# The context's block maximum over partitions by TensorE transposes and VectorE instead of GpSimd, and row loads issued ahead of the second store

### What is the reference?

```python
wb = w.reshape(E, N // 128, 128, K // 128, 128)
amax = jnp.max(jnp.abs(wb), axis=(2, 4), keepdims=True)     # context: over rows and columns of a block
safe = jnp.maximum(amax, 1e-6)
q = (wb * (448.0 / safe)).astype(jnp.float8_e4m3fn)
wq = q.astype(jnp.float32) * (safe / 448.0)
...
x = x + jnp.einsum('emk,enk->emn', xq, wq)                  # attention, xq from _layernorm(x)
x = x + ffn(_layernorm(x))                                  # gate, top 6 of 32 experts, shared expert
```

### Which lines change?

The maximum along each partition goes into the first 8 columns of a zeroed 128x128 fp32 tile. TensorE transposes the tile into PSUM, VectorE takes the maximum of each row there and copies it along 128 columns, and TensorE transposes this back, so that each partition has the 8 maxima in PSUM, where VectorE reads them. GpSimd's `all_max` is gone from its order. VectorE takes the context's maximum at the head of a step. SyncE issues the loads of the next input and context tiles ahead of the second store.

```diff
+        ident_f = sb("ident_f", [P, P], F32)
+        max_rows, max_all = sb("max_rows", [P, P], F32), sb("max_all", [P, P], F32)
+        max_one = sb("max_one", [P, 1], F32)
...
+        ps_max = ps_gu[:, 1, 0:2 * P].rearrange("p (a n) -> p a n", a=2)
...
-            def stores(i):
+            def around(i, x=True, ctx=True, cols=True):
                 store_x1(i)
                 if not isinstance(i, int) or i < TT - 1:
                     load_res(i + 1)
+                if x:
+                    load_q(X, i + (LEAD + 1))
+                if ctx:
+                    load_q(CTX, i + (CLEAD + 1))
                 store_x2(i)
-            stores(0)
-            load_q(X, LEAD + 1)
-            load_q(CTX, CLEAD + 1)
+                if cols:
+                    store_xt(i - 1)
...
-            def all_max(c):
-
-                pool.wait_ge(block_max, c + 1)
-                pool.sem_inc(pool_turn, 1)
-                g.partition_all_reduce(amax[:, CTX, :], amax_p[:, CTX, :], P,
-                                       bass.bass_isa.ReduceOp.max).then_inc(block_max_all, 1)
...
+            def turn_max(c):
+                pe.wait_ge(block_max, c + 1)
+                nc.tensor.transpose(ps_max[:, 0, :], max_rows[:, :], ident_f[:, :]).then_inc(max_turned, 1)
+
+            def spread_max(c):
+                pe.wait_ge(max_spread, c + 1)
+                nc.tensor.transpose(ps_max[:, 1, :], max_all[:, :], ident_f[:, :]).then_inc(block_max_all, 1)
...
+            with pe.Fori(0, BT - 1) as c:
+                turn_max(c + 1)
+                spread_max(c + 1)
                 tr_ctx(c)
...
+            def step(i, b, x2=True, ctx=True, ctx_max=True):
+
+                attend(i, b, x2_too=x2)
...
+                if ctx_max:
+                    turn_max(i + CLEAD)
                 tr_q(i + 1)
+                if x2:
                     logits(i - 2)
+                if ctx:
+                    tr_ctx(i + BT)
+                if ctx_max:
+                    spread_max(i + CLEAD)
...
             def ctx_max(c):
                 dve.wait_ge(qin_in[CTX], c * 16 + 16)
-                v.tensor_reduce(amax_p[:, CTX, :], blocks(qin[CTX]), AX.X, ALU.max, apply_absolute_value=True)\
+                v.tensor_reduce(max_rows[:, 0:KH], blocks(qin[CTX]), AX.X, ALU.max, apply_absolute_value=True)\
                     .then_inc(block_max, 1)
+
+            def ctx_spread(c):
+                dve.wait_ge(max_turned, c + 1)
+                v.tensor_reduce(max_one[:, :], ps_max[:, 0, :], AX.X, ALU.max).then_inc(max_step, 1)
+                dve.wait_ge(max_step, c + 1)
+                v.tensor_copy(max_all[:, :], max_one[:, :].to_broadcast([P, P])).then_inc(max_spread, 1)
...
-                    mark(step, v.tensor_scalar(safe[:, kind, :], amax[:, kind, :], eps, None, ALU.max))
+                    found = amax[:, X, :] if kind == X else ps_max[:, 1, 0:KH]
+                    mark(step, v.tensor_scalar(safe[:, kind, :], found, eps, None, ALU.max))
...
             def beside(i, x=True, ctx=True, before=True):
 
+                if ctx:
+                    ctx_max(i + CLEAD)
                 residual(i)
+                if ctx:
+                    ctx_spread(i + CLEAD)
                 if x:
                     x_moments(i + LEAD)
                 x2_scale(i)
                 if x:
                     x_scale(i + LEAD)
-                if ctx:
-                    ctx_max(i + CLEAD)
```

More of the change, by code:

```diff
@@ L223, in build @@
             for n in ("qin_in", "qin_free", "rounded", "unrounded", "deq_ready", "nat_high", "nat_ready"))
+        max_turned, max_step, max_spread = (sem(n) for n in ("max_turned", "max_step", "max_spread"))
         xres_in, block_max, block_max_all, ctr_done, ctr_free = (sem(n) for n in (
@@ L252, in build @@
         side_in = [sem(f"side_in{u}") for u in range(2)]
-        CONSTS = 10
+        CONSTS = 12
         X, CTX = 0, 1
@@ L343, in stores @@
                     load_res(i + 1)
+                if x:
+                    load_q(X, i + (LEAD + 1))
+                if ctx:
+                    load_q(CTX, i + (CLEAD + 1))
                 store_x2(i)
-            stores(0)
-            load_q(X, LEAD + 1)
-            load_q(CTX, CLEAD + 1)
+                if cols:
+                    store_xt(i - 1)
+            around(0, cols=False)
             with sp.Fori(1, TT - CLEAD - 1) as i:
[L350 to L353, removed]
+                around(i)
             with sp.Fori(TT - CLEAD - 1, TT - CLEAD + 1) as i:
-                stores(i)
-                load_q(X, i + (LEAD + 1))
-                store_xt(i - 1)
+                around(i, ctx=False)
             for i in range(TT - CLEAD + 1, TT):
[L359 to L362, removed]
+                around(i, x=i < TT - LEAD - 1, ctx=False)
                 c = STAGES + i - (TT - CLEAD + 1)
@@ L433, in _ @@
             g.memset(group8[:, :], -3.0e38).then_inc(const_ready, 1)
-            pool.wait_ge(pool_step, 2)
+            g.memset(max_rows[:, :], 0.0).then_inc(const_ready, 1)
+            g.memset(ident_f[:, :], 0.0).then_inc(pool_step, 1)
+            pool.wait_ge(pool_step, 3)
+            g.affine_select(out=ident_f[:, :], in_=ident_f[:, :], compare_op=ALU.not_equal, fill=1.0, base=0,
+                            pattern=[[-1, P]], channel_multiplier=1).then_inc(const_ready, 1)
             g.affine_select(out=ident[:, :], in_=ident[:, :], compare_op=ALU.not_equal, fill=1.0, base=0,
@@ L492, in low_of_x2, with beside @@
                 g.tensor_tensor(x2nat[:, 1, :], x2f, x2nat[:, 0, :], ALU.subtract).then_inc(x2_ready, 1)
-            def beside(i, ctx=True, next_ctx=True, x2=True):
+            def beside(i, ctx=True, x2=True):
                 dequantise(X, i + (LEAD - 1))
@@ L498, in beside @@
                     dequantise(CTX, i + (CLEAD - 1))
-                if next_ctx:
-                    all_max(i + CLEAD)
                 low_of_nat(X, i + (LEAD - 1))
@@ L505, in beside @@
                     low_of_x2(i)
-            all_max(0)
-            with pool.Fori(0, BT - 1) as c:
+            with pool.Fori(0, BT) as c:
                 dequantise(CTX, c)
-                all_max(c + 1)
                 low_of_nat(CTX, c)
-            dequantise(CTX, BT - 1)
-            low_of_nat(CTX, BT - 1)
             dequantise(X, 0)
             low_of_nat(X, 0)
-            all_max(BT)
             beside(-1, x2=False)
-            with pool.Fori(0, TT - CLEAD) as i:
+            with pool.Fori(0, TT - CLEAD + 1) as i:
                 beside(i)
-            beside(TT - CLEAD, next_ctx=False)
             for i in range(TT - CLEAD + 1, TT):
                 if i < TT - LEAD + 1:
-                    beside(i, ctx=False, next_ctx=False)
+                    beside(i, ctx=False)
                 else:
@@ L538, in _ @@
             g.memset(zeros, 0.0).then_inc(pool_step, 1)
-            pool.wait_ge(pool_step, 3)
+            pool.wait_ge(pool_step, 4)
             pool.sem_inc(zeros_ready, 1)
@@ L543, in pad_four @@
                 g.tensor_copy(pad_now[:, :], pad_idx[:, ds(q * 4, 4)]).then_inc(pool_step, 1)
-                pool.wait_ge(pool_step, q + 4)
+                pool.wait_ge(pool_step, q + 5)
                 pool.sem_inc(pool_turn, 1)
@@ L562, in _ @@
                                   ).then_inc(pool_step, 1)
-                    pool.wait_ge(pool_step, q * 2 + (u + 4 + E // 4))
+                    pool.wait_ge(pool_step, q * 2 + (u + 5 + E // 4))
                     pool.sem_inc(pool_turn, 1)
@@ L610, in gather @@
                         bounds_check=last_row, oob_is_err=False).then_inc(gat_in[u], 16)
-            step0 = 3 + E // 4 + TT
+            step0 = 4 + E // 4 + TT
             gather(0, 0, step0 + 1)
@@ L680, in logits @@
                 ins.then_inc(logits_done, 1)
-            with pe.Fori(0, BT) as c:
+            turn_max(0)
+            spread_max(0)
+            with pe.Fori(0, BT - 1) as c:
+                turn_max(c + 1)
+                spread_max(c + 1)
                 tr_ctx(c)
+            tr_ctx(BT - 1)
+            turn_max(BT)
+            spread_max(BT)
             tr_q(0)
-            for i in (0, 1):
-                attend(i, 0, x2_too=False)
-                tr_q(i + 1)
[L688 to L693, removed]
-                    logits(i - 2)
-                    if b < B - 1:
-                        tr_ctx(i + BT)
+            def step(i, b, x2=True, ctx=True, ctx_max=True):
+                attend(i, b, x2_too=x2)
+                if isinstance(i, int) and i == 0:
+                    turn_max(BT + 1)
+                    spread_max(BT + 1)
+                if ctx_max:
+                    turn_max(i + CLEAD)
+                tr_q(i + 1)
+                if x2:
+                    logits(i - 2)
+                if ctx:
+                    tr_ctx(i + BT)
+                if ctx_max:
+                    spread_max(i + CLEAD)
+            step(0, 0, x2=False)
+            step(1, 0, x2=False)
```

(14 more changed lines are left out.)

### What does the profiler show before the change?

One profiled execution on the slowest core, in us unless ns is written; L12 is line 12 of the kernel. 1 busy time (PEld: TensorE's weight loads), 2 busy tenths in 40 slices (PEclk: granted clock), 3 DMA queues, 4 the chain that ended last, 5 costly groups with the idle time before them and its releaser, 6 DMA issues.

```text
span 7113.4 us, 89519 instructions
## 1 busy us (share of the span) xinstructions
PE 6460.4 (91%) x32678; PEld 3079.8 (43%) x32679; DVE 1619.6 (23%) x2586; ACT 1032.1 (15%) x1206; POOL 3385.2 (48%) x2190
## 2 busy tenths in 40 slices
PE   0554577999999999999999999999999999999998
PEld 0232333444444444444444444444444444444444
DVE  3555584001111111111111111111111111114555
ACT  1333341111111111111111111111111111110000
POOL 3454575445433555336543464355546446533222
PEclk9777788999999999999999999999999999999999
DMA  1222344998555556555555565555656555649877
GB/s 52 86 99 96 106 150 154 340 336 287 151 137 138 152 153 166 137 137 159 155 152 143 141 166 154 139 152 154 166 141 167 153 141 163 168 117 259 260 257 224
DMA packets 1146756, 1175.21 MB, mean 165 GB/s; under 512 B 867296, under 2 KB 867296, under 8 KB 1146720
## 3 DMA queue, kind: packets, MB, share of 16 engines
q10 hardware_dynamic: 902352, 477.20, 28.5%
q1 hardware_dynamic: 184464, 487.80, 21.0%
q0 software_dynamic: 59904, 209.75, 8.1%
HBM read 647.63 MB, written 327.16 MB: 137 GB/s over the span
## 4 chain that ended last, share of the span: by engine, by line
PE 81%; issue 8%; DMA 4%; POOL 4%; DVE 3%; ACT 0%; SPq 0%; POOLq 0%; ACTq 0%; DVEq 0%
PE ps_gu L636 53%; PE ps_d L636 24%; POOL wts L487 2%; PE ps_d L739 2%; DMA hT<-hid_hl 2%; DMA wts<-in_x 2%; PE ps_d L737 2%; POOL wts L492 1%; POOL wts L478 0%; DVE amax_p L1050 0%; DVE stats_q L1108 0%; DVE wts L1284 0%; POOL wts L480 0%; SPq L321 0%; ACT wts L843 0%
## 5 line engine op out<-in xcount | busy, mean ns | idle before, releaser
L636 PE MATMUL ps_gu<-wts,xT 128*128 128x512 f16 (+1 forms) x19584 | 3929.7, 362 | 9.2 <-DVEq L1324 4.0
L636 PEld LDWEIGHTS ps_gu<-wts,xT 128*128 128x128 f16 x19584 | 1894.8, 98 | 2040.0 <-issue 121.2
L636 PE MATMUL ps_d<-wts,hT 128*128 128x512 f16 x8160 | 1810.5, 380 | 26.8 <-DMA hT<-hid_hl 26.8
L462 POOL TENSOR_SCALAR wts<-stage 128x1408 f16<-128x1408 f32 (+1 forms) x476 | 588.0, 1235 | 2259.9 <-PE ps_d L739 2243.3
L1236 DVE SCALAR_TENSOR_TENSOR hid<-ps_gu,sil 128x704 f32<-128x704 f32 x272 | 242.4, 891 | 4572.7 <-ACT sil L936 4421.4
L465 POOL TENSOR_TENSOR wts<-stage,wts 128x1408 f16<-128x1408 f32 (+1 forms) x476 | 1232.2, 2589 | 39.8
L636 PEld LDWEIGHTS ps_d<-wts,hT 128*128 128x128 f16 x8160 | 799.0, 98 | 980.8 <-DMA hT<-hid_hl 21.1
L463 POOL TENSOR_SCALAR stage<-stage 128x1408 f32<-128x1408 f32 (+1 forms) x476 | 628.6, 1321 | 0.0
L936 ACT ACTIVATE sil<-ps_gu 128x704 f32<-128x704 f32 x272 | 205.9, 757 | 2844.8 <-PE ps_gu L636 2514.1
L958 ACT ACTIVATE dout<-ps_d 128x1024 f32<-128x1024 f32 x240 | 245.6, 1023 | 2176.2 <-DMA xT<-xin 1960.9
L627 PE MATMUL ps_t<-ident,wts 128*128 128x128 f16 x1024 | 88.4, 255 | 362.7 <-POOL wts L487 358.3
(11 more groups left out here) (149 smaller groups left out, 2215.6 us busy)
## 6 DMA issues: line engine op xcount, KB each, us to landing
rows_d<-dout ACTq DMA_DIRECT2D x240, 512.0 KB
xin<-rows_x ACTq DMA_DIRECT2D x211, 512.0 KB, 3.3
stage<-in_L_ffn_w_down SPq DMA_DIRECT2D x384, 256.0 KB, 3.2
stage<-in_L_ffn_w_gate SPq DMA_DIRECT2D x256, 352.0 KB, 3.3
stage<-in_L_ffn_w_up SPq DMA_DIRECT2D x256, 352.0 KB, 3.9
wts<-in_x SPq DMA_DIRECT2D x64, 512.0 KB, 5.6
rows_x<-wts SPq DMA_DIRECT2D x64, 512.0 KB, 3.3
wts<-rows_x SPq DMA_DIRECT2D x64, 512.0 KB, 8.1
```

Of the source, the lines that this page charges most:

```text
L462: g.tensor_scalar(high, raw, WSCALE, 1.0, ALU.mult, ALU.mult).then_inc(conv_step, 1)
L636: ins = nc.tensor.matmul(dst[c], left, right[c], start=(first and a == 0), stop=(last and a == 2))
```

### How long did it take before?

| | before |
|---|---|
| median of 3 runs | 7116.78 us (7114.62 to 7140.23) |
| the profiled execution, its time | 7115.12 us |
| its span in the profile | 7113.4 us |
| busy in the span: TensorE | 6460.4 us (91%) |
| busy: VectorE | 1619.6 us (23%) |
| busy: ScalarE | 1032.1 us (15%) |
| busy: GpSimd | 3385.2 us (48%) |
| mean granted TensorE clock over the span | 0.964 |

### What happened to the run time?

The edit saved 2.7% of the run time.

The changed kernel takes 6951.2 us (median of 4 runs, 6940.44 to 6961.73) against 7120.67 us for the kernel before (4 runs, 7114.62 to 7140.23). The ratio is 0.9734, with a 95% interval of 0.9692 to 0.9776: faster by 2.7%, about half of what was forecast.

A forecast was written before the change was run, and what follows sets the result against it. No engine was taken as full: a loop through the all-reduce and the load behind the store bound each 31.28 us attention step. Savings of 259, 64 and some 12 us summed to 335 us: 6780 us, range 6725 to 6845.

The forecast's parts named there:

- the saving in the steps with context work: Attention phase, steps with context: 20.5 us a step, a saving of 10.8 us on 24 context tiles, 259 us.
- one price of 13.6 us: All-reduce in an attention step: 6.4 us to its result plus 7.2 us before GpSimd's next work, gone with the change.
- the second wait: Attention step: VectorE idle 9.60 us for the load behind the second store, expected to go with the new load order.
- The new way's cost: Two transposes, two small VectorE operations and handovers per step: under 5 us, bounded by 1.21 us each, part beside other work.
- The first eight tiles: Start of the attention phase (12.9 to 158.0 us): from about 18 us a tile to near 10, saving 64 us.
- The floor: Busy time per attention step, 17.0 us on VectorE, 16.4 us on TensorE and GpSimd; new step estimated at 20.5 us.
- The steps without context: Attention steps that have no context work: expected to save some 12 us.
- The feed-forward phase: The feed-forward part of the kernel: expected to stay as it was.
- The way to slower: Attention: context load and TensorE's in-order waits close a 36 us loop, about 7165 us; chance of slower 0.02.

### Why was the prediction right in direction and wrong in size?

The main cause of the outcome: GpSimd's all-reduce over partitions, 13.85 us of GpSimd's time in a step, is gone, and the attention phase got shorter by about 179 us in the profiled executions (first feed-forward product at 947.4 instead of 1126.2 us). With SyncE's new order of loads alone, the all-reduce kept, the kernel took 7092.07 us against 7119.03 us; with everything but that order it took 6957.95 us, the same as the full change within its interval. What cut the saving in half: without the all-reduce GpSimd's subtractions run while VectorE scales, and VectorE's operations wait them out. With these subtractions cut to 8 columns the step (one input tile and one context tile) fell from 26.24 to 20.73 us, and 126 of the 140 us by which the saving in the steps with context work fell short came back. That run takes some of GpSimd's own work away too, but VectorE was the nearly full engine with the whole subtractions (91%) and with the short ones (93%).

- **What bounds the kernel.** The forecast read the 6.4 us up to the all-reduce's result and the 7.2 us behind it as one price of 13.6 us that closes the loop. That was right: with only the order of the loads changed, GpSimd's other pieces stood without a gap around 13.85 us, and the step was 29.61 us instead of 30.94 us. The 9.60 us that VectorE waited for the load behind the store, which the forecast named as the second wait, was thus mostly that same loop seen from VectorE: without it the step fell by 1.33 us.
- **The new way's cost.** Forecast: under 5 us, part of it beside other work. In the first tiles it is 3.2 us, from the end of the maximum along the partitions (50.20 us) to the first use of the result (53.42 us), of which a copy held up by GpSimd is 1.69 us. Right. In the timeline of the changed kernel:

```profile
48.98 1.22 DVE L1072 TENSOR_REDUCE max_rows<-wts 128x8 f32<-128x1024 f32 x1 [0.67 <-DMA wts<-in_ctx]
...
53.42 0.17 DVE L1101 TENSOR_SCALAR safe<-ps_gu 128x8 f32<-128x8 f32 x1 [0.64 <-PE ps_gu L651]
```

- **The first eight tiles.** Forecast: 64 us saved, near 10 us a tile. Measured: 59.2 us, 11.7 us a tile. Near: each tile holds a scaling of 2.08 us (0.17 us at other places) and that copy of about 1.7 us (0.23 us at its shortest).
- **The floor, the step that failed.** The forecast named VectorE as the engine that would bind next, which it was. But it took VectorE's busy time before, 17.0 us of a step, for its floor and put the new step at 20.5 us, which made 259 us over 24 context tiles. Measured: a step of 26.24 us, and 119.5 us. VectorE's busy time became 24.0 us a step (228.28 of 250 us in the changed kernel, times 26.24): the two 128x8 scalings take 1.9 us more each, the product 1.9 us more, and the copy and the row maximum add 1.8 us, together 7.5 us by these rows, where the busy time grew by 7.0 us. Busy time of one engine, read where the other engine was held in the all-reduce, is no floor for a stretch in which both run. With the subtractions out of the way VectorE's busy time was 19.2 us and the step 20.73 us. That this is close to 20.5 us is in part luck: no row was given for the 3.5 us put on top of 17.0 us, and the copy still waited for GpSimd there.
- **What would have shown it.** In the kernel before, VectorE's scalings fell into the 7.2 us behind the all-reduce's result, in which GpSimd did no other work; the same scaling took 171 ns in the median, though 1641 ns at its longest. In the last steps of the same trace, without the all-reduce, a 128x4 operation of VectorE took 2.10 us beside a GpSimd subtraction that took 3.19 us instead of 2.12 us:

```profile
973.14 1.22 DVE L1086 TENSOR_TENSOR wts<-wts,to_q 128x1024 f32<-128x1024 f32 x1
973.16 3.19 POOL L487 TENSOR_TENSOR wts<-wts 128x1024 f16<-128x1024 f32 x1 [2.61 <-ACT wts L835]
...
974.28 2.10 DVE L1169 TENSOR_SCALAR chosen<-chosen 128x4 f32<-128x4 f32 x1
```

The sum needed those rows, not the ones in mid-phase alone.
- **The steps without context.** Forecast: some 12 us saved. Measured: 1.1 us. They held no all-reduce, and with the new order of loads alone they took 147.0 us against 147.6 us before.
- **The feed-forward phase.** Forecast: unchanged. It was 25.5 us longer in the profiled execution, which hides part of the attention phase's saving in that execution; the medians differ by 169 us. Its cause was not tested.
- **The way to slower** (the context's load and TensorE's in-order waits close a loop of 36 us) did not come about: VectorE waited 13.4 us for the context's loads in 450 us, and with the two transposes, the row maximum and the copy left out the step was still 24.31 us.

The Trainium skill, page "SBUF — State Buffer", section "Who interferes with whom", states that VectorE and GpSimd share a pair of ports under an exclusive lock held for the whole instruction, which a scaling or a copy of VectorE within SBUF can take and, against reads of GpSimd, an operation with two SBUF inputs contends for. The traces agree: 0.17 us became 2.07 us for a scaling, 1.22 us became 3.12 us for the product with two inputs, and VectorE's maximum along the partitions took 1.20 to 1.22 us throughout.

### What carries over to other kernels?

Before a long operation is taken off one engine, look at what the other engines did while it ran: work that had a clear way there will meet that engine's next work. Where two engines are seen to wait each other's instructions out, the larger of their times is too low a floor: here 17.0 us of VectorE and 16.4 us of GpSimd in a step before became a step of 26.24 us, between the larger one and the sum. Look in the trace for an instruction whose time differs tenfold at one shape. An operation's price is the spacing of its engine's neighbouring work, not the duration in its row: here 13.85 us against 0.39 us.

### What did the runs show of the hardware that was not expected?

A small operation of VectorE can cost a whole instruction of GpSimd, however little it does: 128x4 and 128x8 scalings took 1.9 to 2.1 us beside subtractions of 2.12 us, and the profile counts that wait as busy time. It goes both ways: GpSimd's subtraction of 8 columns took 0.23 us alone and 2.49 us beside two sums of VectorE.

GpSimd's next work began 7.2 us after the all-reduce's result in the step shown of the kernel before, and no row says what it waited for. The trace of the kernel before has rows for a change of GpSimd's configuration, by line:

```profile
L472 POOLq MODIFY_POOL_CONFIG  x64: 11/11/12, 7.2 to 879.4; - x64
```

```profile
L487 POOLq MODIFY_POOL_CONFIG  x60: 108/108/108, 30.9 to 885.5; - x60
```

The first 64 stand at the line of the 32 all-reduces, the other 60 at that of the subtractions behind them, and 16 more at the line of the dequantising; the changed kernel has none at the two lines that are left, L476 and L485. The Trainium skill, page "GPSIMD Engine Reference", section "2.1 Instruction dispatch", gives about 6 us for the first call of code that such a change has just loaded, with no visible instruction. The gaps of 5.9 and 7.5 us before and behind the all-reduce are of that size, but no run here took the change of configuration alone away, so that this is their cause is only argued.

A transpose of 128x128 fp32 values on TensorE took 0.33 to 0.48 us in the step shown, so the two are a small part of a step.
